# Two-layer conditioned transformer on 8 cores: a re-planned front, rotor angles on GpSimd, row 1's up half on VectorE

**Profile.** One profiled execution on the slowest core, in us unless ns is written; L12 is line 12 of the kernel. 1 busy time (PEld: TensorE's weight loads), 2 busy tenths in 40 slices (PEclk: granted clock), 3 DMA queues, 4 the chain that ended last, 5 costly groups with the idle time before them and its releaser, 6 DMA issues.

```text
span 209.7 us, 2924 instructions; the slowest of 8 cores (204.2 to 209.7 us)
## 1 busy us (share of the span) xinstructions
PE 185.9 (89%) x970; PEld 141.5 (67%) x970; DVE 149.0 (71%) x283; ACT 121.6 (58%) x208; POOL 83.1 (40%) x81
## 2 busy tenths in 40 slices
PE   6388999989988999999999999897989977999592
PEld 6266964854446457897876878686877855887480
DVE  4449367668873598469782429869999999997231
ACT  1213495068215797999998999996553553410031
POOL 5516800000011000566225581424779959684100
PEclk9855555589975799999999999999999999999757
DMA  5712433369940000000000000000000000000000
GB/s 115 177 12 41 100 102 101 101 177 289 278 179 0 3 0 0 3 0 0 2 0 3 0 3 0 0 3 0 0 0 0 2 0 3 0 0 0 3 25 25
DMA packets 12042, 9.15 MB, mean 44 GB/s; under 512 B 1214, under 2 KB 11004, under 8 KB 12028
## 3 DMA queue, kind: packets, MB, share of 16 engines
q1 hardware_dynamic: 11072, 8.73, 15.1%
q10 hardware_dynamic: 700, 0.21, 0.9%
q0 software_dynamic: 256, 0.04, 0.2%
HBM read 6.35 MB, written 0.26 MB: 32 GB/s over the span
## 4 chain that ended last, share of the span: by engine, by line
PE 48%; DVE 13%; ACT 13%; issue 11%; POOL 9%; DMA 4%; ACTq 1%; POOLq 0%; DVEq 0%
PE ring L854 8%; POOL prod L491 4%; DMA x<-in_L_attn_rel_emb_dram 4%; PE ring L758 3%; PE ring L714 3%; PE ring L810 3%; PE pa L870 3%; PE side L810 2%; ACT gsc L1337 2%; PE pa L771 2%; DVE prod L1982 2%; PE side L582 2%; ACT gsc L1343 2%; PE pb L771 2%; POOL prod L483 2%
## 5 line engine op out<-in xcount | busy, mean ns | idle before, releaser
L854 PE MATMUL ring<-ht,wgu 128*128 128x256 f32 x128 | 31.0, 386 | 0.8 <-DVE upc L1922 0.5
L854 PEld LDWEIGHTS ring<-ht,wgu 128*128 128x128 f32 x128 | 24.2, 196 | 4.7 <-issue 2.2
L916 PE MATMUL pb<-prod,wo 128*128 128x256 f32 x96 | 23.6, 382 | 0.9 <-POOL prod L491 0.8
L466 POOL TENSOR_TENSOR x<-xt,ya 128x256 f32<-128x256 f32 x2 | 1.5, 726 | 51.7 <-ACT ya L1307 51.7
L916 PEld LDWEIGHTS pb<-prod,wo 128*128 128x128 f32 x96 | 17.9, 190 | 4.5 <-POOL prod L491 1.7
L483 POOL TENSOR_TENSOR prod<-o_raw,rotors 128x512 f32<-128x512 f32 x12 | 15.5, 1304 | 4.8 <-PE pb L916 4.4
L474 POOL TENSOR_TENSOR gsc<-gsc,rows 128x512 f32<-128x512 f32 x8 | 11.5, 1444 | 14.9 <-ACT gsc L1343 14.9
L491 POOL TENSOR_TENSOR prod<-prod,rotors 128x512 f32<-128x512 f32 x12 | 15.2, 1275 | 4.1 <-DVE prod L1982 4.1
L447 POOL TENSOR_TENSOR rstd<-veps,mhalf 128x2 f32<-128x2 f32 x8 | 6.8, 845 | 25.4 <-DVE veps L1793 17.6
L870 PE MATMUL pa<-upc,wdown 128*128 128x256 f32 x64 | 16.0, 382 | 0.0
L1287 ACT ACTIVATE prob<-ring 128x1024 f32<-128x1024 f32 x12 | 12.0, 1025 | 3.9 <-PE ring L758 3.3
(11 more groups left out here) (323 smaller groups left out, 431.7 us busy)
## 6 DMA issues: line engine op xcount, KB each, us to landing
wgu<-_L_ffn_gate_up_proj_dram SPq DMA_DIRECT2D x1, 2048.0 KB, 11.2
rows<-qk_part SPq DMA_DIRECT2D x18, 64.0 KB
sc_all<-qk_part SPq DMA_DIRECT2D x16, 64.0 KB
wo<-in_L_attn_Wo_dram SPq DMA_DIRECT2D x1, 512.0 KB, 12.9
wk<-in_L_attn_Wk_dram SPq DMA_DIRECT2D x1, 512.0 KB, 7.1
wv<-in_L_attn_Wv_dram SPq DMA_DIRECT2D x1, 512.0 KB, 6.2
upc<-in_L_wmod_dram SPq DMA_DIRECT2D x1, 384.0 KB, 5.8
x_in<-in_L_attn_x_dram SPq DMA_DIRECT2D x2, 128.0 KB, 3.1
```

The costliest lines, as they stand in the source:

```text
L854: last = mm(ring[:, n % 2, g * 512 + j * L:g * 512 + (j + 1) * L], lhsT=wgu[:, 2 * n + j, g:2 * D:2], rhs=ht[:, b, :], start=True, stop=Tr ...
L916: last = mm(pb[:, 0:L], lhsT=wo[:, (n - 1) // 2, 2 * c + j, :], rhs=prods[(b * CC + c) % 3][:, n - 1, j * L:(j + 1) * L], start=(c == 0 an ...
```

**Old kernel.**

| | before |
|---|---|
| time, median of 3 | 213.53 us (211.55 to 214.06) |
| the profiled execution: its time, span of its slowest core | 211.69 us, 209.7 us |
| busy on that core: TensorE, VectorE, ScalarE, GpSimd | 185.9, 149.0, 121.6, 83.1 us |
| chain that ended last: TensorE, VectorE, ScalarE, GpSimd, DMA | 48%, 13%, 13%, 9%, 4% |
| granted TensorE clock, mean of the cores | 0.872 to 0.925 |
| DMA issues into the q and k rows, row 0 and row 1 | 18 and 18 |

**Computes.**

```python
# per batch row: x is 256 x 128, H = 16 heads of 8, 16 experts, top 4
h = layernorm(x) * (1 + ca) + sa                 # sa..gb from silu(c) @ wmod
q, k, v = split(h @ Wqkv + bqkv)
scores = (q @ k.T + shift(q @ rel_emb.T)) / sqrt(8)
x = x + ga * (softmax(scores) @ v @ Wout + bout)
h = layernorm(x) * (1 + cb) + sb
gate, up = h @ gate_up_proj + gate_up_bias       # even, odd columns
act = (clip(up, -7, 7) + 1) * min(gate, 7) * sigmoid(1.702 * min(gate, 7))
x = x + gb * sum_e(score_e * (act_e @ down_proj_e + down_bias_e))
# layer 1: phase memory; rotors = exp(1j * t * freqs), k = exp(1j * 10 * (h @ Wk))
out = real(cumsum(v * rotors) * conj(rotors)) / sqrt(t) * g_pos
out = out + real(cumsum(v * conj(shift(k))) * k) / sqrt(t) * g_assoc
x = x + ga1 * (out @ Wo)
x = x + gb1 * sigmoid(xr @ W_r.T) * (relu(xk @ W_k.T)**2 @ W_v.T)   # after a third modulated layernorm
```

**Patch.**

- q and k of a head lie side by side in the rows, so a part that both need in the same place goes with one copy: 6 main and 9 rest copies for a row instead of 8 and 10; row 1's head marks are a DMA copy of row 0's.
- Row 0's first parts of q and k are written straight from PSUM (ScalarE, VectorE), its second parts by one VectorE subtraction.
- Small loads move from GpSimd's and ScalarE's queues to SyncE's and ScalarE's; the relative embedding is loaded whole with one issue.
- The rotor angles are reduced by GpSimd (five operations) and their magnitude is taken by ScalarE; before, VectorE did both.
- Row 1's up half of the experts is clipped by VectorE, as row 0's already was; before, ScalarE did it with two operations.
- The lists of all engines are in a new order, and the number of identity matmuls is 30 instead of 38: in the list ahead of the second pass of row 0 13 instead of 26, none instead of 3 between the rows, 17 instead of 9 at the end.

```diff
-        rows_0 = sc_all[:, :, :].rearrange("p e t -> p (e t)").bitcast(BF16).rearrange("p (n h t) -> p n h t", n=2, t=L)
-        sc_rows = (sc_all[:, :, :], rows_1[:, :, :, :].rearrange("p n h t -> p (n h t)").bitcast(F32).rearrange("p (e t) -> p e t", e=E))
-        q_rows = (rows_0[:, 0, :, :], rows_1[:, 0, :, :])
-        k_rows = (rows_0[:, 1, :, :], rows_1[:, 1, :, :])
+        rows_0 = sc_all[:, :, :].rearrange("p e t -> p (e t)").bitcast(BF16).rearrange("p (h n t) -> p h n t", n=2, t=L)
+        sc_rows = (sc_all[:, :, :], rows_1[:, :, :, :].rearrange("p h n t -> p (h n t)").bitcast(F32).rearrange("p (e t) -> p e t", e=E))
+        q_rows = (rows_0[:, :, 0, :], rows_1[:, :, 0, :])
+        k_rows = (rows_0[:, :, 1, :], rows_1[:, :, 1, :])
...
+        def copy_row(eng, b, n, m, r, step, end, done):
+
+            rows = (q_rows[b], k_rows[b])[n]
+            eng.dma_start(rows[r:end:step, :, :], qk_part[:, b, m, n, :]).then_inc(SET[done + str(b)], 16)
+
+        def copy_both(eng, b, m, r, step, end, done):
+
+            both = (rows_0, rows_1)[b]
+            eng.dma_start(both[r:end:step, :, :, :].rearrange("p h n t -> p h (n t)"), qk_part[:, b, m, :, :].rearrange("p n t -> p (n t)")).then_inc(SET[done + str(b)], 16)
+
         def main_row(eng, b, n, m, r):
 
-            rows = (q_rows[b], k_rows[b])[n]
-            eng.dma_start(rows[HR + r:R1:len(MAIN), :, :], qk_part[:, b, m, n, :]).then_inc(SET["main" + str(b)], 16)
+            copy_row(eng, b, n, m, HR + r, len(MAIN), R1, "main")
+
+        def main_both(eng, b, m, r):
+
+            copy_both(eng, b, m, HR + r, len(MAIN), R1, "main")
...
             def spread(b):
 
                 need(sp, "part0", b, 1)
-                for n, m, r in ((0, 0, 0), (1, 0, 0), (0, 0, 1), (1, 0, 2)):
-                    main_row(sp, b, n, m, r)
-                need(sp, "part1", b, 1)
-                for n, m, r in ((1, 1, 1), (0, 1, 2)) + ((0, 1, 3), (1, 1, 3)) * b:
-                    main_row(sp, b, n, m, r)
+                if b == 0:
+                    main_row(sp, 0, 0, 0, 1)
+                    sp.wait_ge(*upto("k0"))
+                    main_both(sp, 0, 0, 0)
+                else:
+                    main_row(sp, 1, 0, 0, 1)
+                    main_row(sp, 1, 1, 0, 2)
+                    main_both(sp, 1, 0, 0)
+                second_ready(sp, b)
+                main_both(sp, b, 1, 3)
+                main_row(sp, b, 0, 1, 2)
+                if b == 1:
+                    main_row(sp, 1, 1, 1, 1)
 
             def spread_rest(b):
 
-                for r, (i, j) in enumerate(TAIL):
-                    if r == 0:
-                        need(sp, "part2", b, 1)
-                    for rows, n, m in ((q_rows[b], 0, i), (k_rows[b], 1, j)):
-                        sp.dma_start(rows[R1 + r:KR:len(TAIL), :, :], qk_part[:, b, m, n, :]).then_inc(SET["rest" + str(b)], 16)
+                need(sp, "part2", b, 1)
+                copy_both(sp, b, 2, R1 + 4, len(TAIL), KR, "rest")
+                for r, (i, j) in enumerate(TAIL[0:4]):
+                    for n, m in ((0, i), (1, j)):
+                        copy_row(sp, b, n, m, R1 + r, len(TAIL), KR, "rest")
...
             spread(0)
             spread_rest(0)
             spread(1)
             spread_rest(1)
+            sp.wait_ge(*upto("hot_3"))
+            sp.dma_start(k_rows[1][0:HR, :, :], k_rows[0][0:HR, :, :]).then_inc(SET["rest1"], 16)
...
+            def turns_off(c):
+
+                pool.wait_ge(*upto("whole" if c == 1 else "ang_1"))
+                if c == 1:
+                    pool.wait_ge(*upto("m2_ps"))
+                pool.tensor_scalar(off, whole, -(C1, C2)[c - 1], None, ALU.mult).then_inc(*mark("off_%d" % c))
+
+            def angles(c):
+
+                pool.wait_ge(*upto("off_%d" % c))
+                pool.tensor_tensor(ang, ang, off, ALU.add).then_inc(*mark("ang_%d" % c))
+
+            def angles_clip():
+
+                pool.wait_ge(*upto("ang_2"))
+                pool.tensor_scalar(ang, ang, PI_IN, -PI_IN, ALU.min, ALU.max).then_inc(*mark("ang"))
...
-            warm(11, ring[:, 0, 0:512])
+            warm(8, ring[:, 0, 0:512])
+            head_1(0)
             turn_conditions()
-            head_1(0)
+            modulations(0, 0, 2, "m0_ps")
+            head_3(0)
             turn_rel()
             turn_qk_bias()
-            modulations(0, 0, 2, "m0_ps")
-            head_3(0)
             head_5(0)
+            head_1(1)
+            warm(1, ring[:, 0, 0:512])
+            head_3(1)
             head_6(0)
-            head_1(1)
             warm(3, ring[:, 0, 0:512])
-            head_3(1)
             head_5(1)
             turn_columns()
-            modulations(0, 2, 6, "m1_ps")
-            head_6(1)
-            modulations(1, 0, 6, "m2_ps")
             first_scores(0)
             first_scores(1)
-            turn_bias()
+            head_6(1)
+            warm(1, side[:, 0:512])
             first_scores(2)
-            turn_ffn()
-            turn_inv()
             first_scores(3)
             first_scores(4)
-            warm(1, side[:, 512:1024])
+            modulations(0, 2, 6, "m1_ps")
             first_scores(5)
             first_scores(6)
             first_scores(7)
-            warm(9, side[:, 512:1024])
+            modulations(1, 0, 6, "m2_ps")
             turn_max(0)
-            warm(2, ring[:, 0, 512:1024])
+            turn_bias()
+            turn_ffn()
             scores_t(0, 0)
...
-            warm(3, ring[:, 0, 0:512])
+            turn_values(0)
+            turn_max(1)
+            attn_out_1(0)
+            scores_t(1, 0)
+            attn_out_2(0)
+            scores_t(1, 1)
             norm_mean(0, "2")
-            turn_max(1)
-            scores_t(1, 0)
-            norm_variance(0, "2")
-            scores_t(1, 1)
             scores_t(1, 2)
...
+            mix_3(0)
             norm_mean(1, "4")
-            warm(2, ring[:, 0, 0:512])
+            warm(5, ring[:, 0, 0:512])
             norm_variance(1, "4")
             norm_deviation(1, "4")
-            mix_3(0)
-            warm(4, ring[:, 0, 0:512])
+            warm(9, ring[:, 0, 0:512])
             mix_1(1)
-            warm(3, ring[:, 1, 0:512])
+            warm(3, ring[:, 0, 512:1024])
             mix_2(1)
...
+            def part_q():
+
+                need(act, "qk_ps", 0, 1)
+                act.wait_ge(*upto("bcol"))
+                af(qk_part[:, 0, 0, 0, :], head_bank[0][:, 0:L], ACT.Identity, scale=float(DH) ** -0.5,
+                   bias=bq[:, 0:1]).then_inc(S["part0"], 1)
...
-            def up(b, n):
-
-                need(act, "gu_ps", b, n + 1)
-                need(act, "dn", b, n - NU + 1)
-                for j in range(2):
-                    af(upc[:, n % NU, j * L:(j + 1) * L], ring[:, n % 2, 512 + j * L:512 + (j + 1) * L], ACT.Relu, scale=-1.0,
-                       bias=gub_t[:, 1, 2 * n + j:2 * n + j + 1]).then_inc(S["upr" + str(b)], 1)
-
-            def clip_up(b, n):
-
-                ups_read(act, b, n)
-                af(upc[:, n % NU, :], upc[:, n % NU, :], ACT.Relu, scale=-1.0, bias=up_top[:, 0:1]).then_inc(S["upc"], 1)
...
+                if b == 0:
+                    tt(qk_part[:, 0, 0, 1, :], key_bank[0], relb[:, :], ALU.add).then_inc(*mark("k0"))
+                tt(qk[:, b, 1, :], key_bank[b], relb[:, :], ALU.add).then_inc(S["k_sb"], 1)
+                if b == 0:
+                    need(dve, "part0", 0, 1)
                 ts(qk[:, b, 0, :], head_bank[b][:, 0:L], bcol[:, 0:1], float(DH) ** -0.5, ALU.add, ALU.mult).then_inc(S["q_sb"], 1)
-                tt(qk[:, b, 1, :], head_bank[b][:, L:2 * L], relb[:, :], ALU.add).then_inc(S["k_sb"], 1)
+
+            def second_part():
+
+                need(dve, "part0", 0, 1)
+                dve.wait_ge(*upto("k0"))
+                need(dve, "q_sb", 0, 1)
+                need(dve, "k_sb", 0, 1)
+                tt(qk_part[:, 0, 1, :, :], qk[:, 0, :, :], qk_part[:, 0, 0, :, :], ALU.subtract).then_inc(*mark("p1"))
...
-            def expert_last(b, n):
-
-                need(dve, "upc", b, n + 1)
-                need(dve, "gsc", b, n + 1)
-                stt(out=upc[:, n % NU, :], in0=upc[:, n % NU, :], scalar=1.0 - LIMIT, in1=gsc[:, n % NG, :],
-                    op0=ALU.add, op1=ALU.mult).then_inc(S["act"], 1)
...
+            up_first(1, 0)
             experts_out(0)
-            phase_weights()
             centre(0, "3")
+            up_first(1, 1)
+            last_first(1, 0)
+            up_first(1, 2)
             epsilon(0, "3")
-            expert_last(1, 0)
+            last_first(1, 1)
+            up_first(1, 3)
             scale(0, "3")
-            expert_last(1, 1)
-            expert_last(1, 2)
+            last_first(1, 2)
+            last_first(1, 3)
```

(242 more changed lines are left out.)

360 lines of the change are left out of this document (155 added, 205 removed).

**Estimate beforehand.** Limits: TensorE at half clock in front, TensorE beside ScalarE after 80 us, VectorE full from 140 us. About 5 us in front plus 2 to 3 us between rows, less 1 us, gave 206.5 us, between 201 and 212 us.

**Outcome.** The edit cost 6.5% of the run time.

The changed kernel takes 227.06 us (median of 4 runs, 225.8 to 227.72) against 213.19 us before (211.55 to 214.06): ratio 1.065, 95% interval 1.055 to 1.075. It is slower by 6.5%. The profiled execution took 226.97 us, with core spans of 220.2 to 225.2 us; before they were 204.2 to 209.7 us. Runs in which one die ran at a lower clock than the other are left out of ratios; for three of the experiments too few were left to form one, and single times and core spans are given instead.

The account below looks back on a forecast made before the run.

Parts of the forecast that it names:

- The front starts earlier, 4 to 5 us: Before row 0's first scores: parts straight from PSUM and two copies fewer bring first scores from 26.7 to near 22 us.
- Between the two rows 2 to 3 us: Between the rows: row 1's maxima finish under row 0's scores, so real scores replace idle matmuls, priced at 2 to 3 us.
- The sum, 7 to 8 us at the end: Whole kernel: about 5 us by row 0's transposed scores plus 2 to 3 us between the rows, before 1 us off.
- The up half on VectorE, 1 us lost: Experts: sixteen operations of some 0.41 us, 6.6 us, move from ScalarE to VectorE, which is full after 140 us; 1 us off.
- GpSimd has time for the angles: Rotor angles moved off VectorE: the forecast said GpSimd has time for them and put no cost on it.
- The rival named: Row 0's scores: without idle matmuls half clock may give back 6 to 7 us, leaving 213 us; within 2% had 0.22.

**Why the prediction was wrong.**

The forecast was 206.5 us, faster, and the kernel takes 227.06 us, slower by 6.5% (before: 213.19 us). The main cause is that the rotor angles' reduction on GpSimd, whose multiplications and additions on 128 x 2048 elements take 5.4 and 4.5 us each, holds VectorE's small operations on SBUF as long as they run. With this part alone added to the kernel before, it takes 227.87 us, ratio 1.071; with it alone undone in the changed kernel, 212.12 us; with it kept on GpSimd and cut into instructions of 256 columns, 210.07 us.

- **The front starts earlier, 4 to 5 us by direct writes and fewer copies.** The gain came, but mostly from elsewhere. By the median of the cores first scores of row 0 began 5.9 us earlier (18.5 against 24.4 us), the transposed ones 6.4 us (34.3 against 40.8 us); between the slowest cores 8.1 and 8.6 us. Of the 5.9 us, 4.4 us lie ahead of the k tile, where the forecast had counted nothing, and 1.4 us between k tile and first issue, where the direct writes act; from the first issue to first scores it is 6.9 us, 7.0 us before, so the fewer copies show nothing there. That the size came near was luck. Loads and lists changed ahead of the k tile; which of them gave the 4.4 us was not tried.
- **Between the two rows 2 to 3 us, by maxima under row 0's scores.** This did not show in the changed kernel: row 1's first scores lay 1.3 us behind, its transposed ones 5.8 us (slowest cores). With the angles back on VectorE, on the five cores that keep the clock, row 1's transposed scores begin at 53.1 us (median), against 61.1 us on the three such cores before: 8.0 us ahead, where row 0's are 6.5 us ahead. That is 1.5 us, not 2 to 3.
- **The sum, 7 to 8 us at the end.** Even without the GpSimd part the lead at the first expert matmul is 3.7 us (72.0 against 75.7 us, medians) on cores that keep the clock, since some 4 us of the 8.0 are lost on the way through row 1's attention. What loses them was not tried.
- **The up half on VectorE, 1 us lost.** Nothing: from the first expert matmul to the end it is 128.5 us before and 128.0 us after. Sixteen operations of 0.48 us (priced at 0.41) were added to a VectorE that had 20 us free from 80 to 140 us. The stretch holds other changes too, so this is their sum; the up half was not tried alone.
- **The angles cost nothing: "GpSimd has time for the angles."** This step failed, and it alone turns the sign. GpSimd was idle from 26.6 to 60.7 us, and so it had time; but the step asked only whether GpSimd is free, and not what its work does to VectorE. It was put at nothing, and with it undone the kernel takes 15 us less. VectorE operations on 128 x 8, 128 x 8 and 128 x 16 elements, about 0.2 us each before, took 3.48, 1.70 and 4.26 us; row 1's values waited behind them, and TensorE stood still for 5.9 us. One on 128 x 2, 0.22 us before, then took 5.13 us, ending within 0.03 us of GpSimd's; row 1's maxima waited behind it, and TensorE stood still for 3.0 us. The same happens a second time at the router of row 0, timeline of the changed kernel:

```profile
78.80 4.54 POOL L510 TENSOR_TENSOR prod<-prod,upc 128x2048 f32<-128x2048 f32 x1
...
82.14 1.24 DVE L1911 TENSOR_TENSOR lsh<-lg,top 128x32 f32<-128x32 f32 x1
...
83.42 1.89 POOL L515 TENSOR_SCALAR prod<-prod 128x2048 f32<-128x2048 f32 x1
...
83.75 1.68 DVE L1921 SCALAR_TENSOR_TENSOR exm<-repl,ex 128x16 f32<-128x16 f32 x2
...
87.06 0.38 PE L879 MATMUL ring<-ident,sc 128*16 128x128 f32 x2 [1.80 <-DVE sc_part L1938]
```

  The subtraction at 82.14 us took 1.24 us (0.19 us in the kernel before) and the pair at 83.75 us 1.68 us (0.26 us); the turn of the scores, and with it the experts, wait for them.
- **The rival named, half clock for want of idle matmuls in row 0's scores, back to 213 us.** The clock did stay at 0.50 from 50 to 70 us on all eight cores, but the larger loss is the waits. With the GpSimd work in short instructions, six of the eight cores stood at 0.50 from 50 to 60 us as well, and the experts began at 81.4 instead of 94.8 us (median of cores). With TensorE's waits filled by 26 idle matmuls and the GpSimd instructions left long, they began at 88.8 us in one execution.
- **The time without the failed step.** With the angles back on VectorE, 212.12 us lies at the upper end of the forecast range, near the 213 us of the rival, but not by what the rival named. In row 0's scores, from 40 to 46 us, the clock was 1.00 on five cores and 0.84 to 0.97 on the other three, with 13 idle matmuls ahead instead of 26; on those three it fell to 0.50 by 46 us, and these took 205.6 to 210.2 us, the other five 197.4 to 199.7 us. Putting 11 idle matmuls back in that kernel held seven of eight cores at 202 to 204.4 us and left one at 212 us, so it took 215.24 us. Whether missing idle matmuls are what lets the clock fall is therefore indicated and not shown; in the kernel before, with all 38, five of eight cores fell as well, from 50 or 60 us on.

What stays open: why the same list, over 95% busy on either core, keeps the full clock on one core and loses it on another; how the loss divides exactly between waits and clock; and why beside GpSimd instructions of 256 columns VectorE was not held even to the end of one of them.

**What to carry to other kernels.**

Before work is moved to an idle GpSimd, list what VectorE does in that stretch: each small VectorE operation on SBUF can last as long as the longest single GpSimd instruction beside it, and everything behind it waits. If the work has to go there, cut it into short instructions (here 256 columns: 17 us less than with 2048). Price a gain in a list that all cores run by the slowest core: here a list that held the clock on five cores of eight, and took 197.4 to 199.7 us on them, brought nothing, as the slowest core took 210.2 us.

**What the runs showed of the hardware.**

- A VectorE tensor_scalar within SBUF, 128 x 16 and 128 x 2 elements, ended within 0.04 us of a GpSimd operation that had begun before it (4.26 and 5.13 us instead of about 0.2 us). Of two operations with two SBUF inputs, a maximum was let go 1.7 us ahead of the end of a GpSimd multiplication, and a subtraction ended 0.04 us after a GpSimd addition (1.24 us instead of 0.19 us). A copy out of PSUM took 0.18 us, as ever.
- The rule of the Trainium skill in "SBUF — State Buffer", section "Who interferes with whom", speaks of the whole instruction. With GpSimd instructions of 256 columns, 0.85 us each, tensor_scalar operations took 0.17 to 0.40 us, so no hold of a whole piece showed. Beside a GpSimd subtraction on 128 x 512, 1.74 us, one of 128 x 6 ended within 0.02 us of it (0.39 us instead of 0.17 us): a hold does not need 2048 columns.
- On GpSimd 128 x 2048 float32 took 5.4 us for a multiplication by a constant, 4.5 us for an addition, and 1.9 us for a clip by minimum and maximum.
- The granted clock of cores with the same list differs in one execution: 0.50 on three cores and 1.00 on five, from 50 to 60 us (angles back on VectorE), worth some 10 us on a core (median span 209.4 against 198.9 us).
